# Pooling, setup and attention in one block, with the first batch's norm inside the pooling

**Profiler page.** How to read it: one execution, slowest core, us unless ns; L and a number is a source line. 1 busy time by engine, 2 the same in 40 slices (tenths; PEclk the granted TensorE clock), 3 DMA queues, 4 the chain that set the end, 5 groups by cost and what they waited for, 6 DMA issues and landing times.

```text
span 1020.4 us, 17472 instructions
## 1 busy us (share of the span) xinstructions
PE 822.1 (81%) x3870; PEld 554.4 (54%) x3870; DVE 708.9 (69%) x2020; ACT 539.8 (53%) x1170; POOL 688.3 (67%) x734
## 2 busy tenths in 40 slices
PE   6999999999367888878778876338888887887838
PEld 3555555555233554545445534227777776666637
DVE  3999999999698879889787663614444444444448
ACT  4777777777166665756656632113333333333348
POOL 3999999999710127677776677736777777777720
PEclk9999999999669989999999897759999999998969
DMA  5433433442160001111111139223444444444269
GB/s 197 152 123 127 156 128 123 139 148 82 40 142 0 1 9 51 41 40 43 45 43 41 46 131 423 104 67 100 111 111 111 108 108 108 112 111 106 78 252 343
DMA packets 82458, 112.30 MB, mean 110 GB/s; under 512 B 12368, under 2 KB 53712, under 8 KB 81360
## 3 DMA queue, kind: packets, MB, share of 16 engines
q1 hardware_dynamic: 63952, 80.69, 24.8%
q0 software_dynamic: 13312, 28.47, 8.4%
q10 hardware_dynamic: 5120, 2.30, 1.2%
HBM read 76.28 MB, written 35.13 MB: 109 GB/s over the span
## 4 chain that ended last, share of the span: by engine, by line
POOL 19%; PE 18%; issue 13%; DVE 11%; ACT 8%; DMA 2%; ACTq 1%; POOLq 0%; SPq 0%; DVEq 0%
POOL ys L1341 9%; POOL xs L1027 9%; PE ps_out L1370 5%; DVE hT L1521 3%; PE ps_ln_out L1393 2%; DVE arena L1086 2%; POOL ln_rstd L1003 2%; DVE arena L1089 1%; ACTq L1286 1%; PE ps_out L779 1%; PE ps_out L1365 1%; PE ps_out L1367 1%; ACT wide L942 1%; ACT arena L892 1%; ACT arena L902 1%
## 5 line engine op out<-in xcount | busy, mean ns | idle before, releaser
L1341 POOL DMA_INDIRECT ys<-wide,e_dest x224 | 214.6, 958 | 88.9 <-issue 54.9
L1027 POOL DMA_INDIRECT xs<-scatter_rows,r_slot_int x192 | 196.4, 1023 | 76.3 <-issue 53.6
L208 POOL TENSOR_TENSOR x_weighted<-x_T,x_exp 128x512 f32<-128x512 f32 x128 | 163.1, 1275 | 27.9 <-ACT x_exp L200 27.9
L162 PE MATMUL ps_logit<-x_T,tok_wT_sb 128*128 128x512 f32 x256 | 131.7, 597 | 0.0
L1370 PE MATMUL ps_out<-arena,wide 128*128 x384 | 104.0, 413 | 29.3 <-ACT half_x_hi L1406 20.6
L1414 ACT ACTIVATE wide<-ps_out 128x256 f32<-128x256 f32 x112 | 42.7, 383 | 130.5 <-PE ps_out L1370 100.6
L154 PEld LDWEIGHTS ps_xT<-ident,x_in 128*128 128x128 f32 x512 | 64.6, 142 | 76.1 <-issue 75.6
L180 ACT ACTIVATE x_T<-ps_xT 128x512 f32<-128x512 f32 x128 | 76.4, 597 | 53.1 <-PE ps_xT L154 53.1
L1370 PEld LDWEIGHTS ps_out<-arena,wide 128*128 128x128 f32 x384 | 72.8, 202 | 51.6 <-issue 43.0
L170 PE MATMUL ps_logit<-x_max_bias,x_minus 128*128 128x512 f32 x192 | 98.6, 595 | 0.9 <-ACT x_max_bias L187 0.9
L233 DVE TENSOR_REDUCE x_max<-ps_logit 128x32 f32<-128x512 f32 x128 | 87.5, 683 | 13.8 <-PE ps_logit L162 13.7
(11 more groups left out here) (252 smaller groups left out, 1806.9 us busy)
## 6 DMA issues: line engine op xcount, KB each, us to landing
x_in<-in_x SPq DMA_DIRECT2D x32, 1024.0 KB, 5.3
e_rows<-xs SPq DMA_DIRECT2D x192, 70.0 KB
arena<-ys SPq DMA_DIRECT2D x16, 768.0 KB, 15.2
arena<-in_gu SPq DMA_DIRECT2D x4, 2048.0 KB
xs<-p_zeros SPq DMA_DIRECT2D x4, 1120.0 KB, 12.7
arena<-in_down SPq DMA_DIRECT2D x4, 1024.0 KB
ys<-wide,e_dest POOLq DMA_INDIRECT x224
xs<-scatter_rows,r_slot_int POOLq DMA_INDIRECT x192
```

Source lines behind the costliest of these rows:

```text
L162: nc.tensor.matmul(psL[v % R][:, :], wT[:, :], xT[:, v, :], start=True, stop=True)\
L208: nc.gpsimd.tensor_tensor(xe[:, v % R, :], xT[:, v, :], ex[:, v % R, :], ALU.mult)\
L1027: nc.gpsimd.indirect_dma_start(out=xs, out_offset=bass.IndirectOffsetOnAxis(ap=sli[:, q, k:k + 1], axis=0), in_=rows[:, q, k // K, :], in_ ...
L1341: pool.indirect_dma_start(out=ys, out_offset=bass.IndirectOffsetOnAxis(ap=dest[:, q, n:n + 1], axis=0), in_=yb[:, q, n, :], in_offset=None ...
```

**Old kernel.**

| what | us |
|---|---|
| profiled execution, time / span | 1022.23 / 1020.4 |
| PE, DVE, ACT, POOL busy in the span | 822.1, 708.9, 539.8, 688.3 |
| first load of x issued (two of 1 MB) | 3.59 |
| first transposes of the pooling | 9.12 |
| last product of the pooling (hT) | 268.40 |
| setup block: bias matmuls on PE (L619, L622) | 2.27 and 0.99 |
| first batch's norm: its transposes start | 275.20 |
| rotation table on DVE (L1076, L1080) | 280.36 to 284.67 |
| second batch's statistics on DVE (L1038) | 284.59 |
| POOL memset 128x512 (L596) | 0.52 |

**Reference program.**

```python
def tok(x, W, b):                      # x (8, 8192, 128), chunks of 16 positions
    xr = x.reshape(8, 512, 16, 128)
    a = softmax(einsum("bncd,ed->bnce", xr, W) + b, axis=-2)
    return sum(xr * a, axis=-2)        # h (8, 512, 128)

h = tok(x, W, b)
h = h + attn(layernorm(h))             # 8 batches of 512 tokens
h = h + ffn(layernorm(h))              # 64 experts, 6 of them per token, 2 shared
# attn: u, v, z = conv_module(x): layernorm * ln_g + ln_b, projection, silu, convolution over 3 tokens;
#       q and k: rotary(z * gamma[i] + beta[i]), i = 0..3; attention in groups of 64 and a linear part;
#       gate, conv_module, residual
```

**Modification.** Three blocks become one. The first block's loads and the identity, the pooling, the setup and the attention now follow one another in each engine's own program, joined by semaphores. x's first megabyte is loaded in four pieces, the first of them ahead of tok_wT and par. The bias matmuls, the folds (now on ScalarE) and the first batch's norm are steps between turns of the pooling. The clearing of buffers and the plan's constants come first on GpSimd. The rotation table moves from VectorE to GpSimd, behind its last turn of the pooling, with zs as scratch. The pooling's buffers lie in those of the attention; its last 8 turns are written out instead of looped.

```diff
+    def pipeline(eng, lag, steps, between):
...
+        def written_out(begin, end):
+            for u in range(begin, end):
+                turn(u, u % (2 * UNITS))
+                for step in between.get(u, ()):
+                    step()
+        written_out(0, 4 * UNITS)
+        with eng.Fori(2, NSUPER // 2 - 1) as i:
+            for v in range(2 * UNITS):
+                turn(i * (2 * UNITS) + v, v)
+        written_out(LAST + 1 - 2 * UNITS, LAST + 1 + lag)
+
+    def on_sp(sp):
+        sp.dma_start(xin[:, 0, 0], x_v[0, :, 0]).then_inc(first_loaded[0], 16)
+        sp.dma_start(mem["tok_wT"][:, :], later["tok_wT"]).then_inc(consts, 16)
+        sp.dma_start(mem["par"][:, :], later["par"]).then_inc(consts, 16)
+        for k in range(1, UNITS):
+            sp.dma_start(xin[:, 0, k], x_v[0, :, k]).then_inc(first_loaded[k], 16)
+        sp.dma_start(mem["w"][:, :], w_d).then_inc(raw_loaded, 16)
+        sp.dma_start(mem["ow"][:, :, :], ow_d).then_inc(raw_loaded, 16)
+        sp.dma_start(xin[:, 1], x_v[1]).then_inc(loaded[1], 16)
+        for dst, src in later["rest"]:
+            sp.dma_start(dst[:], src).then_inc(later_loaded, 16)
...
+FOLD, EARLY = 4, LAST - 6
...
+        stage0["pe"](pe, {FOLD: (projection_biases,), EARLY: (lambda: s1a(0, 0),), EARLY + 5: (lambda: s1c(0, 0),)})
...
+        def fold():
+            act.wait_ge(bias_mm, 1)
+            for c in range(5):
+                nc.scalar.activation(w[:, c * P:(c + 1) * P], w[:, c * P:(c + 1) * P], ACT.Copy,
+                                     scale=pc("ln_g", c // 2)).then_inc(folded, 1)
+            for f in range(2):
+                nc.scalar.activation(ow[:, f, :], ow[:, f, :], ACT.Copy, scale=pc("out_g", f)).then_inc(folded, 1)
...
+        stage0["act"](act, {FOLD + 1: (fold,), EARLY + 4: (lambda: s1r(0, 0),), EARLY + 6: (lambda: s1c(0, 0),)})
...
+        def rotation_table():
+            pool.wait_ge(w_loaded, 16 * 5)
+            pool.wait_ge(halved, 4)
+            for i in range(4):
+                nc.gpsimd.tensor_scalar(rot[:, i, :], cos[:, :], pc("beta", i), None, ALU.mult).then_inc(rot_half, 1)
+                need(pool, rot_made, i)
+                nc.gpsimd.tensor_scalar(zs[:, :], sin[:, :], pc("beta_sw", i), None, ALU.mult).then_inc(rot_half, 1)
+                pool.wait_ge(rot_half, 2 * i + 2)
+                nc.gpsimd.tensor_tensor(rot[:, i, :], rot[:, i, :], zs[:, :], ALU.add).then_inc(rot_made, 1)
+
+        stage0["pool_first"](pool)
+        clear()
         plan_pool(pool)
+        stage0["pool"](pool, {EARLY + 2: (lambda: s1a(0, 0),)})
+        rotation_table()
         batch_pipeline(pool, {1: {"a": s1a}, 3: {"c": s3c}, 4: {"a": s4a}, 5: {"e": s5e}})
...
         def s2z(b, q):
             dve.wait_ge(conv, b * 5 + 1)
+            if b == 0:
+                dve.wait_ge(w_loaded, 16 * 5)
+                dve.wait_ge(rot_made, 4)
...
+        scale_parameters()
+        stage0["dve"](dve, {FOLD + 2: (add_biases,), EARLY + 1: (lambda: s1a(0, 0),),
+                            EARLY + 3: (lambda: s1n(0, 0), lambda: s1r(0, 0))})
```

More of the change, by code:

```diff
@@ L49, in need, with pool_chunks @@
         eng.wait_ge(semaphore, value)
-def pool_chunks(nc, mem, sem, x_dram, later, later_loaded):
-    SUPER, UNITS = 2048, 4
-    NSUPER = B * S // SUPER
+SUPER, UNITS = 2048, 4
+NSUPER = B * S // SUPER
+LAST = NSUPER * UNITS - 1
+UNITS_OF_BATCH = T * CHUNK // (SUPER // UNITS)
+def pool_chunks(nc, mem, sem, x_dram, w_d, ow_d, later, later_loaded, buffers, banks, pooled):
     A, GU = 4, 32
@@ new lines, in pool_chunks, with small @@
+    R = 4
+    xin = buffers["xin"].rearrange("p (n u k) -> p n u k", n=2, u=UNITS)
+    xT = buffers["xT"].rearrange("p (v k) -> p v k", v=2 * R)
+    ex, xe = ([h for b in buffers[n] for h in (b[:, 0:512], b[:, 512:1024])] for n in ("ex", "xe"))
+    eh = buffers["eh"].rearrange("p (v g c) -> p v g c", v=R, g=GU)
+    shifted, minus = buffers["rest"][:, 0:512], buffers["rest"][:, 512:512 + P]
+    at_small = [0]
+    def small(*shape):
+        n = math.prod(shape)
+        view = buffers["small"][:, at_small[0]:at_small[0] + n]
+        at_small[0] += n
+        names = [f"d{k}" for k in range(len(shape))]
+        return view.rearrange(f"p ({' '.join(names)}) -> p {' '.join(names)}", **dict(zip(names[1:], shape[1:])))
@@ new lines, in pool_chunks @@
+    mx, mb = small(2, GU), small(R, GU)
+    esum, wsum, rec = small(2, UNITS, GU), small(2, UNITS, GU), small(2, UNITS, GU)
+    psL, psX = banks[0:4], banks[4:6]
+    b_tok = par[:, PAR["tok_b"]:PAR["tok_b"] + 1]
+    loaded = [sem(f"x_loaded{i}") for i in range(2)]
+    first_loaded = [sem(f"x_first_loaded{i}") for i in range(UNITS)]
+    consts, zeroed, ident_made = sem("consts_loaded"), sem("ident_zeroed"), sem("ident_made")
+    raw_loaded = sem("raw_w_loaded")
+    transposed, copied, logits = sem("x_transposed"), sem("x_copied"), sem("x_logits")
@@ new lines, in pool_chunks, with counted @@
+    maxed, biased, subtracted, exped = sem("x_maxed"), sem("x_biased"), sem("x_subtracted"), sem("x_exped")
+    weighted, esummed, wsummed = sem("x_weighted_ok"), sem("x_esummed"), sem("x_wsummed")
+    minus_made = sem("x_minus_made")
+    subtracted_pe = sem("x_subtracted_pe")
+    ehalved, inverted = sem("x_ehalved"), sem("x_inverted")
+    POOL_HALVES = (0, 1, 2)
+    ON_PE = (0, 2, 3)
+    def counted(units, u, v):
+        k = v % UNITS
+        return (u - k) * len(units) + UNITS * sum(w <= k for w in units)
@@ new lines, in subtracted_by, with wait_subtracted, turn @@
+    def subtracted_by(u, v):
+        if v % UNITS in ON_PE:
+            return subtracted_pe, counted(ON_PE, u, v)
+        return subtracted, counted([w for w in range(UNITS) if w not in ON_PE], u, v)
+    def wait_subtracted(eng, u, v):
+        if not isinstance(u, int) or u >= 0:
+            eng.wait_ge(*subtracted_by(u, v % UNITS))
+    def pipeline(eng, lag, steps, between):
+        def turn(u, v):
+            for lag, step in steps:
+                w = u - lag
+                if not isinstance(u, int) or 0 <= w <= LAST:
+                    step(w, (v - lag) % (2 * UNITS))
+        def written_out(begin, end):
[8 more added lines that the diff above has]
+        written_out(LAST + 1 - 2 * UNITS, LAST + 1 + lag)
@@ new lines, in on_sp @@
+    def on_sp(sp):
[9 more added lines that the diff above has]
+            sp.dma_start(dst[:], src).then_inc(later_loaded, 16)
+        with sp.Fori(1, NSUPER // 2) as i:
+            for n in range(2):
+                sp.wait_ge(transposed, (i * 2 + n - 1) * UNITS)
+                sp.dma_start(xin[:, n], x_v[bass.ds(i * 2 + n, 1)].rearrange("o p u k -> (o p) u k"))\
+                  .then_inc(loaded[n], 16)
@@ new lines, in on_pe, with transposes, project, subtract @@
+    def on_pe(pe, between):
+        pe.wait_ge(ident_made, 1)
+        pe.wait_ge(consts, 32)
+        def transposes(u, v):
+            n, k = v // UNITS, v % UNITS
+            if k == 0:
+                need(pe, loaded[n], (u - v) * (16 // (2 * UNITS)) + 16 * n)
+            if isinstance(u, int) and u < UNITS:
+                pe.wait_ge(first_loaded[u], 16)
+            need(pe, copied, u - 1)
+            for a in range(A):
+                mm = nc.tensor.transpose(psX[v % 2][:, a * P:(a + 1) * P],
+                                         xin[:, n, k, a * D:(a + 1) * D], ident[:, :])
+            mm.then_inc(transposed, 1)
+        def project(u, v):
+            pe.wait_ge(copied, u + 1)
+            need(pe, exped, u - (R - 1))
+            nc.tensor.matmul(psL[v % R][:, :], wT[:, :], xT[:, v, :], start=True, stop=True)\
+              .then_inc(logits, 1)
+        def subtract(u, v):
+            if v % UNITS not in ON_PE:
+                return
+            pe.wait_ge(biased, u + 1)
+            if isinstance(u, int) and u == 0:
+                pe.wait_ge(minus_made, 1)
+            nc.tensor.matmul(psL[v % R][:, :].rearrange("d (g c) -> d g c", g=GU), minus[:, :],
+                             mb[:, v % R, :].unsqueeze(2).to_broadcast([P, GU, CHUNK]), start=False, stop=True,
+                             skip_group_check=True).then_inc(subtracted_pe, UNITS)
+        pipeline(pe, 3, ((0, transposes), (3, subtract), (1, project)), between)
@@ new lines, in on_act, with copy, add_bias, exp @@
+    def on_act(act, between):
+        act.wait_ge(consts, 32)
+        def copy(u, v):
+            act.wait_ge(transposed, u + 1)
+            need(act, weighted, u - (2 * R - 1))
+            nc.scalar.activation(xT[:, v, :].rearrange("d (g a q) -> d a g q", g=GU, a=A),
+                                 psX[v % 2][:, :].rearrange("d (a g q) -> d a g q", a=A, g=GU),
+                                 ACT.Copy).then_inc(copied, 1)
+        def add_bias(u, v):
+            act.wait_ge(maxed, u + 1)
+            wait_subtracted(act, u - R, v)
+            nc.scalar.activation(mb[:, v % R, :], mx[:, v % 2, :], ACT.Identity, bias=b_tok).then_inc(biased, 1)
+        def exp(u, v):
```

(177 more changed lines are left out.)

249 lines of the change are left out of this document (16 added, 233 removed).

**Forecast.** TensorE was taken to pace the pooling, then an almost back-to-back VectorE. After start gains, pooling costs and GpSimd's table, normalisation and shuffle about 5 us earlier, passed to the end, gave 1016.5 us, range 1009.5 to 1021.5.

**Effect.** The kernel needs nearly the same time, 0.35% more.

The changed kernel takes 1025.88 us (median of 22 runs, 1023.73 to 1029.07) against 1022.93 us of the kernel before in the same comparison: ratio 1.0035, interval [1.0027, 1.0044]. It is slower by a third of a per cent, where 1016.5 us and a range from 1009.5 to 1021.5 were forecast. The profiled execution has a span of 1023.2 us, 2.8 more than before.

What follows compares the result with a forecast made beforehand.

Steps and rivals of the forecast that it cites:

- The table's size: Behind GpSimd's last pooling product: four times two tensor-scalars at 0.85 us and one sum of 1.26, about 12.5 us, to 283.
- The path: After the pooling: GpSimd's rotation table follows its last product, a root queues behind it, and VectorE's second normalisation waits, starting near 284.
- The worst case that the prediction named: GpSimd's tensor-scalars as long as its products: table ends 3.5 us later; with 2 us more pooling stalls, 1022 us.
- The head start: At the start: a quarter of x's megabyte, issued at about 0.8 us, is there near 4.7 instead of 9.12: 4.4 us gained.
- the biases and folds: In the pooling loop: bias matmuls cost perhaps 2 us, folds on a 74% busy ScalarE about 1.
- The pooling's tail: Norm in an almost full VectorE, about 3.3 us, plus a wait for GpSimd's roots: about 4 more; last product about 270.5.
- The tail as the rival cause: Experiments' rival: the pooling ending 4.6 us later makes the loss, the table is covered; time stays 1021 to 1026 us.
- The sum: From the pooling's last product near 270.5 us through the table to 283: second normalisation near 284 in place of 287.99.
- The stretch that was put at 11 us: After the pooling: the setup block and the 11 us up to the second batch's statistics vanish, not all of it earned.
- The step from there to the end: After the shuffle, near 286 in place of 290.88: back-to-back VectorE passes about 5 us on to the end.

**Why the prediction was wrong.**

The main cause of the measured loss is the rotation table on GpSimd. It holds that engine for 18.2 us behind the pooling's last product (273.44 to 291.7 us, 12 instructions), where VectorE needed 4.3 (8 instructions). The root of the second batch's norm is queued behind it, and VectorE waits 17.07 us for that root. With the table alone put back on VectorE the changed kernel took 1013.59 us, ratio 0.9896 [0.9862, 0.9929] to the kernel before. With the table alone moved to GpSimd in the kernel before, that took 1032.40 us against 1022.02. Everything else in the change, taken together, is worth about 1%, and the table spent that and 0.35% more. The length of the table does it, more than its place ahead of the root: the root's inputs were there at 274.2 us, so with the two roots (2 us) first the table would end near 294.5, and the first shuffle, which needs the table and came at 295.62, could gain about 1 us. That is an estimate from these rows; no run tried this order.

**The table's size: the term that failed most.** The path was forecast correctly: the product, then the table, then the root, then VectorE. The length was put at 12.5 us, with 0.85 us for each of eight tensor-scalars on GpSimd, as an estimate between its memset of 0.52 and its two-input product of 1.26 us. Seven of the tensor-scalars of 128x512 took 1.56 to 1.57 us, longer than the product, and one 2.08. Eight times the missing 0.71 are 5.7 us, as much as the difference between 12.5 and 18.2. The forecast's own terms, 8 times 0.85 and 4 times 1.26, add up to 11.8; the 0.7 of room above them went to the slowest tensor-scalar and to gaps. On VectorE the same operation took 0.48 us. The worst case that the prediction named, tensor-scalars as long as products, was thus still too short (and 8 times 0.41 are 3.3 us, not the 3.5 that it gave). The Trainium skill, in the GPSIMD Engine Reference, section 4.1 Engine selection, calls VectorE the engine for elementwise work and GpSimd about 2 times slower for two inputs, but "roughly line-rate" for one; the traces agree with its choice of engine and its factor for two inputs (the product 1.26 us on GpSimd, 0.69 on VectorE), not with its rate for one input (1.56 us against 0.48).

**The head start: mis-sized.** A gain of 4.4 us was forecast at the first transposes, with 3 of it given back in the loop. The start moved by 4.52 us (9.12 to 4.60), but all of it was given back by 24 us. ScalarE's table load of 1.28 us, which lay at 3.58 us and was over long before the first copy, now ran at 5.78, behind the wait for the first transposes, and held back the first copy: the lead was 3.17 us there (10.24 to 7.07). The Trainium skill, in ScalarE: Activation LUTs, section What ACT_TABLE_LOAD costs, gives 1283 ns for it; the trace agrees with 1.28 us. Next, the pairs of TensorE passes that make a unit's logits took 1.92 to 2.08 us until about 12 us and 1.02 later; in the kernel before only the first pair was slow, in the changed kernel two. So the earlier start bought mostly slow matmuls: 1.74 us of lead were left at the fourth unit. The bias matmuls, 1.5 us of a TensorE that has no idle time there, and 0.26 us that go just behind ScalarE's folds (19.18 to 21.32 us) took those. The prediction had counted the biases and folds, at 2 and 1 us, but neither the table load nor the slow matmuls.

**The pooling's tail: the size right, its reason only in part.** About 4 us were forecast for the norm inside a full VectorE: 3.3 of its own work and a wait for GpSimd's roots. The changed kernel, level with the old one until unit 120, falls 2.44 us behind at unit 122 and 4.62 at unit 124. VectorE's own insertions are 0.82, 0.36, 0.80 and 0.15 us for the statistics and 1.35, 0.92 and 0.16 for normalisation and shift: 4.56 us together. VectorE did not stand idle for the roots. Two of the insertions were drawn out instead: the 0.80 and the 0.92 are instructions of 128x4 that took 0.17 and 0.15 for the first batch in the kernel before, and each ended within 0.03 us of the end of a GpSimd product that ran beside it. That is 1.4 of the 4.56 us; the work proper is 3.2. With the lost head start, the last product came at 273.01 us, not at about 270.5 (the forecast's terms, 4.4 us gained, then 3 and 4 lost, add up to 271.0 from 268.40; the 1.4 us of head start that were to be left, and 0.6 more at the tail, make up the rest).

**The tail as the rival cause: not the main one.** Its 4.6 us look like the 4.74 by which VectorE's second normalisation is late. But with the norm behind the pooling and the table still on GpSimd the kernel took 1024.99 us, ratio 1.0029 [1.0008, 1.0050]: of 5.57 us by which the pooling's last product came earlier, 2.82 reached VectorE, and none can be told in the time. With the table on VectorE, taking the norm out of the pooling moved the first shuffle by 0.1 us (284.22 to 284.12).

**The sum.** The second normalisation was forecast near 284 us and came at 292.73: 2.5 us of the difference are the pooling's end, 5.7 the table. The last 0.5 us are the last product itself, 0.45, behind which the table starts. The stretch that was put at 11 us, from the old setup block to the second batch's statistics, is 10.0 (274.56 to 284.59); the sum does not use it. The step from there to the end, that a shift at this place is passed on, held in the main: 4.74 us late at the first shuffle, 3.14 from the fifth batch on, 2.8 at the end of the span. With the table on VectorE the lead grew from 6.66 us to 8.9. Both times 2.4 us were gained between the third batch and the fourth, where the trace of the kernel before has 6.83 us at the lower clock level and the changed kernel's 3.41; why it has that longer stretch is not shown.

**What to carry to other kernels.**

Before a piece of work is moved to a less busy engine, look for a row of that operation, with its kind of operands, on that engine. Where there is none, rows of other operations bound it on neither side: here the tensor-scalar took longer than the dearest row of its shape, the two-input product. Then measure it alone first, or let the range reach well beyond that row. Then ask what is queued behind it. An engine that is free on average is not free at the end of a stage: here GpSimd finishes the pooling last, and its next instruction is the one that the others wait for. Moving steps into the last turns of a pipeline saves only what the engines there have idle; here VectorE had next to none, and the pooling ended 4.6 us later for 4.56 us of steps.

**What the runs showed of the hardware.**

GpSimd's tensor-scalar with a scalar per partition, 128x512 in fp32, took 1.56 us (21 of 24 in the three kernels that have the table there; the other three took 1.99 to 2.08), more than its product of two tensors of that shape (1.26 to 1.29 us) and over three times VectorE's 0.48.

GpSimd and VectorE drew each other's instructions out. In the pooling's last turns two VectorE instructions of 128x4 took 0.80 and 0.92 us in place of 0.17 and 0.15 and ended with the GpSimd product beside them, while VectorE's maxima, which read PSUM, kept their 0.69 us beside such products. With the table moved to GpSimd in the kernel before, a VectorE instruction of 128x512 with two tensor inputs took 1.79 us in place of 0.75 beside a GpSimd sum, and the tensor-scalar that GpSimd started next took 1.99 in place of 1.56.

The logits' pairs of passes took 1.92 to 2.08 us before 12 us and 1.02 behind it. In the kernel before, whose TensorE starts at 9.12 us, the first unit's pair took 1.97 us at 10.89 and the second's 1.02 at 13.13. The 1.00 that the views give as granted clock for this start is no measurement: the trace's first record of the clock is at 12.35 us (12.62 in the kernel before), and it is 1.00, which is 2.4 GHz. The slow pairs lie ahead of it. They took as long as the same shape at a recorded 0.50, the lower level of 1.2 GHz (2.07 us at 293.12 in the kernel before), so the lower level is the likely reason, though no record shows it. TensorE did nothing before 4.60 us (9.12 in the kernel before) and then the first transposes and logits. An early start of TensorE was therefore worth less than its 4.52 us.

The place of ScalarE's table load changed with the structure: at the entry of the pooling's block it ran ahead of the first wait, at 3.58 us; inside the one program it ran behind that wait, at 5.78 us.
